# Sorting edges: bucket counts shared with ScalarE, and the first 66 columns numbered in one piece

**Trace summary.** The page is one execution under the profiler, slowest core; times in us unless marked ns, Lnnn a source line. Parts: engine busy times, 40 slices in busy tenths (PEclk is TensorE's granted clock), DMA queues, the critical chain, the costliest instruction groups (busy, mean ns, idle before and its releaser), DMA issues. The chain is left out here.

```text
span 9068.7 us, 123548 instructions
## 1 busy us (share of the span) xinstructions
PE 4697.6 (52%) x20876; PEld 3508.6 (39%) x20877; DVE 4011.0 (44%) x13532; ACT 1857.8 (20%) x5323; POOL 6476.7 (71%) x6615
## 2 busy tenths in 40 slices
PE   0000046555555556796666663455555555465556
PEld 0000035444444444443444443344444444354444
DVE  7786045555411112434777774222222222355555
ACT  0000000000100001122666662000000000155555
POOL 2777777777677776676777775777777777477774
PEclk9999986887777777897888886677777777755556
DMA  1001045555333334234444442333343333533334
GB/s 51 2 2 39 2 125 155 154 154 144 116 107 104 104 103 105 75 139 152 115 115 114 116 109 67 96 104 104 104 104 104 104 104 104 138 80 80 78 80 93
DMA packets 446765, 895.37 MB, mean 99 GB/s; under 512 B 148470, under 2 KB 265076, under 8 KB 439540
## 3 DMA queue, kind: packets, MB, share of 16 engines
q0 software_dynamic: 276352, 607.67, 26.1%
q1 hardware_dynamic: 169972, 282.76, 9.4%
HBM read 767.63 MB, written 108.83 MB: 97 GB/s over the span
## 5 line engine op out<-in xcount | busy, mean ns | idle before, releaser
L573 POOL DMA_INDIRECT g_rows<-h,g_idx x1664 | 1613.9, 970 | 539.2 <-issue 505.6
L573 POOL DMA_INDIRECT l2d_rows<-support,l2d_idx x1664 | 1595.8, 959 | 514.8 <-issue 506.2
L647 PE MATMUL l2d_part<-l2d_rows,l2d_hot 128*128 128x256 f32 x3328 | 1213.3, 544 | 908.8 <-DMA l2d_rows<-support,l2d_idx 905.9
L647 PE MATMUL g_part<-g_rows,g_hot 128*128 128x257 f32 (+1 forms) x3328 | 1197.9, 538 | 907.5 <-DMA g_rows<-h,g_idx 901.6
L647 PEld LDWEIGHTS l2d_part<-l2d_rows,l2d_hot 128*128 128x128 f32 x3328 | 928.6, 286 | 1193.9 <-issue 990.9
L647 PEld LDWEIGHTS g_part<-g_rows,g_hot 128*128 128x128 f32 x3328 | 916.0, 282 | 1157.4 <-issue 958.1
L217 POOL DMA_INDIRECT rec_dst<-so_rec_ring,so_addr_ring x781 | 779.4, 998 | 385.7 <-issue 240.2
L1110 POOL DMA_INDIRECT k_x<-l_rows,l1a_idx x832 | 850.7, 1022 | 280.0 <-issue 233.4
L1110 POOL DMA_INDIRECT k_x<-l_rows,l3a_idx x832 | 809.2, 973 | 331.8 <-issue 235.9
L1247 PE MATMUL l1a_part<-k_x,l1a_hot 128*128 128x264 f32 x1664 | 638.2, 507 | 436.4 <-ACTq L1158 326.2
L1247 PE MATMUL l3a_part<-k_x,l3a_hot 128*128 128x130 f32 x1664 | 567.4, 482 | 388.9 <-DVEq L1443 190.9
(11 more groups left out here) (428 smaller groups left out, 8080.9 us busy)
## 6 DMA issues: line engine op xcount, KB each, us to landing
g_keyrow<-edge_keys SPq DMA_DIRECT2D x104, 512.0 KB, 4.1
l_rows<-l1p_out SPq DMA_DIRECT2D x49, 1056.0 KB
g_rows<-h,g_idx POOLq DMA_INDIRECT x1664, 2.8
l1a_local_row<-edge_locals SPq DMA_DIRECT2D x52, 512.0 KB
l2d_rows<-support,l2d_idx POOLq DMA_INDIRECT x1664, 2.7
l3a_local_row<-edge_locals SPq DMA_DIRECT2D x52, 512.0 KB
k_x<-l_rows,l1a_idx POOLq DMA_INDIRECT x832
k_x<-l_rows,l3a_idx POOLq DMA_INDIRECT x832
```

Of the source, the lines that this page charges most:

```text
L573: pool.indirect_dma_start(out=rows[:, j, u, 0:width], out_offset=None, in_=table, in_offset=bass.IndirectOffsetOnAxis(ap=idx[:, j, u:u + 1 ...
L647: nc.tensor.matmul(flat(part[:, bass.ds((buckets[u] + n * NB) % RUNS, 1), 0:cols]), hot[:, j, u, :], rows[:, j, u, 0:cols], start=False, s ...
```

**Starting point.**

| what | us |
|---|---|
| median of 3 runs | 9084.28 (9073.94 to 9090.14) |
| the profiled execution | 9070.5 |
| its span | 9068.7 |
| ScalarE's first copy to the ring | 147.14 |
| first scatter / last scatter on GpSimd | 148.37 / 1168.92 |
| reload of the sorted records issued | 1170.98 |

**Reference program.**

```
edge_index = jnp.stack([src, dst])
h = jnp.maximum(_layernorm(x, axis=-1), 0.0)
x = x + _L0_gnn_ref(h, ..., edge_index)
# inside: nbr_sum = jax.ops.segment_sum(x[src], dst, num_segments=n)
#         deg = jax.ops.segment_sum(jnp.ones(...), dst, num_segments=n)
```

**Modification.** Four things, all in `sort_edges`.

1. In `place(0, ...)` VectorE counts 25 buckets (0 to 24) by compares, written out rather than in a loop. For the others ScalarE makes 25 sign passes over `bucket` (against the boundaries 24.5 to 48.5, given as a bias per partition in `edge`), each summed into a column of `above`. The difference of two neighbouring sums, halved, is a bucket's count. Two semaphores, `buckets_made` and `compared`, pass the work over and back. The signs themselves go to a part of `todo`. `place(1, ...)` counts as before.
2. The first front is now 66 columns and has a way of its own, `number_first`: one compare of all 49 buckets with 66 columns (`many`, 49 x 66), `start` added to the first column of each bucket, one scan over all 3234 elements that `goes` (zero at each bucket's first column) restarts, one product with the matches, one sum over the buckets.
3. The fronts are `((0, 6), (6, 18), (18, 42), (42, NSG))`: 66, 132, 264 and 320 columns.
4. `many` and the signs are kept in `todo`, so its clearing and the copy of `spare` move behind `tile_buckets(0, ...)`. At the start stand the making of `edge` and `goes` instead.

```diff
-FRONTS = ((0, 9), (9, 27), (27, 49), (49, NSG))
+FRONTS = ((0, 6), (6, 18), (18, 42), (42, NSG))
+BY_VECTOR = 25
...
+        FIRST = FRONTS[0][1] * SG
+        lent = todo[:, :, :].rearrange("p t f -> p (t f)")
+        many = lent[:, 0:NB * FIRST].bitcast(F32).rearrange("p (b n) -> p b n", n=FIRST)
+        signs = lent[:, NB * FIRST:NB * FIRST + CE].bitcast(BF16)[:, 0:CE]
...
+                act.wait_ge(buckets_made, 1)
+                for j in range(NB + 1 - BY_VECTOR):
+                    nc.scalar.activation(signs[:, :], bucket[:, :], ACT.Sign, bias=edge[:, j:j + 1], accum_out=above[:, j:j + 1])
+                    act.drain()
+                act.drain().then_inc(compared, 1)
                 act.wait_ge(placed, 1)
...
-                nc.vector.memset(todo[:, :, :], 0)
+                nc.vector.tensor_scalar(edge[:, :], c.iota[:, BY_VECTOR:NB + 1], -1.0, 0.5, ALU.mult, ALU.add)
+                nc.vector.memset(goes[:, :, :], 1.0)
+                dve.drain()
+                nc.vector.memset(goes[:, :, 0:1], 0.0)
                 dve.wait_ge(iota_made, 2)
-                dve.drain()
-                nc.vector.tensor_copy(todo[:, :, 4], spare[:, :])
...
+                    if k == 0:
+                        dve.drain().then_inc(buckets_made, 1)
+                        for b in range(BY_VECTOR):
+                            nc.vector.tensor_scalar(matchb[:, b % U, :], bucketb[:, :], c.iota[:, b:b + 1], 0.0,
+                                                    ALU.is_equal, ALU.add, accum_out=cnt[:, b:b + 1])
+                            if b % U == U - 1:
+                                dve.drain()
+                        dve.wait_ge(compared, 1)
+                        nc.vector.tensor_tensor(above[:, 0:NB - BY_VECTOR], above[:, 0:NB - BY_VECTOR],
+                                                above[:, 1:NB + 1 - BY_VECTOR], ALU.subtract)
                         dve.drain()
+                        nc.vector.tensor_scalar(cnt[:, BY_VECTOR:NB], above[:, 0:NB - BY_VECTOR], 0.5, None, ALU.mult)
...
+                def number_first(a, b):
+
+                    nc.vector.tensor_tensor(many[:, :, :], bucket[:, a:b].rearrange("p (o n) -> p o n", o=1).broadcast_to([P, NB, b - a]),
+                                            c.iota[:, 0:NB].rearrange("p (b o) -> p b o", o=1).broadcast_to([P, NB, b - a]), ALU.is_equal)
+                    dve.drain()
+                    nc.vector.tensor_copy(lead[:, :], many[:, :, 0])
+                    dve.drain()
+                    nc.vector.tensor_tensor(many[:, :, 0], lead[:, :], start[:, :], ALU.add)
+                    dve.drain()
+                    nc.vector.tensor_tensor_scan(runs[:, :, :].rearrange("p b n -> p (b n)"), goes[:, :, :].rearrange("p b n -> p (b n)"),
+                                                 many[:, :, :].rearrange("p b n -> p (b n)"), 0.0, ALU.mult, ALU.add)
+                    dve.drain()
+                    nc.vector.tensor_copy(many[:, :, 0], lead[:, :])
+                    nc.vector.tensor_copy(start[:, :], runs[:, :, b - a - 1])
+                    dve.drain()
+                    nc.vector.tensor_tensor(runs[:, :, :], runs[:, :, :], many[:, :, :], ALU.mult)
+                    dve.drain()
+                    nc.vector.reduce_sum(pos[:, a:b], runs[:, :, :].rearrange("p b n -> p n b"), AX_X)
+                    dve.drain()
+                    split_places(a, b)
...
                 place(0, rec)
                 for first, end in FRONTS:
                     a, b = first * SG, CE if end == NSG else end * SG
-                    number(a, b)
+                    (number if first else number_first)(a, b)
                     row(addr[:, a:b], P, a, b)
                     dve.drain().then_inc(placed, 1)
                 tile_buckets(0, by_dst)

+                nc.vector.memset(todo[:, :, :], 0)
+                dve.drain()
+                nc.vector.tensor_copy(todo[:, :, 4], spare[:, :])
+                dve.drain()
                 dve.wait_ge(alpha_in, 16)
```

More of the change, by code:

```diff
@@ L179, in sort_edges @@
         alpha_in = box.sem("alpha_in")
+        FIRST = FRONTS[0][1] * SG
+        lent = todo[:, :, :].rearrange("p t f -> p (t f)")
+        many = lent[:, 0:NB * FIRST].bitcast(F32).rearrange("p (b n) -> p b n", n=FIRST)
+        signs = lent[:, NB * FIRST:NB * FIRST + CE].bitcast(BF16)[:, 0:CE]
+        runs = box.sb("runs", [P, NB, FIRST])
+        goes = box.sb("goes", [P, NB, FIRST], BF16)
+        lead = box.sb("lead", [P, NB])
+        edge = box.sb("edge", [P, NB + 1 - BY_VECTOR])
+        above = box.sb("above", [P, NB + 1 - BY_VECTOR])
+        buckets_made, compared = box.sem("buckets_made"), box.sem("compared")
         with nc.Block() as block:
@@ L295, in place @@
                     dve.drain()
-                    with nc.vector.Fori(0, NI) as i:
-                        for u in range(U):
-                            nc.vector.tensor_scalar(matchb[:, u, :], bucketb[:, :], c.iota[:, bass.ds(i * U + u, 1)], 0.0,
-                                                    ALU.is_equal, ALU.add, accum_out=cnt[:, bass.ds(i * U + u, 1)])
-                        dve.drain()
+                    if k == 0:
[8 more added lines that the diff above has]
+                                                above[:, 1:NB + 1 - BY_VECTOR], ALU.subtract)
+                        dve.drain()
+                        nc.vector.tensor_scalar(cnt[:, BY_VECTOR:NB], above[:, 0:NB - BY_VECTOR], 0.5, None, ALU.mult)
+                    else:
+                        with nc.vector.Fori(0, NI) as i:
+                            for u in range(U):
+                                nc.vector.tensor_scalar(matchb[:, u, :], bucketb[:, :], c.iota[:, bass.ds(i * U + u, 1)], 0.0,
+                                                        ALU.is_equal, ALU.add, accum_out=cnt[:, bass.ds(i * U + u, 1)])
+                            dve.drain()
                     dve.drain().then_inc(counted, 1)
@@ L342, in number, with split_places @@
                             dve.drain()
+                    split_places(a, b)
+                def split_places(a, b):
                     nc.vector.tensor_copy(posi[:, a:b], pos[:, a:b])
```

**Outcome.**

| | median of the runs (us) | first scatter | last scatter | last scatter to the end |
|---|---|---|---|---|
| before | 9084.60 (9073.94 to 9090.14) | 148.37 | 1168.92 | 7899.8 |
| predicted | 9012.3 (8998 to 9029) | 75.5 | near 1097 | unchanged |
| after | 9022.03 (9008.76 to 9024.31) | 76.30 | 1107.25 | 7899.8 |

A forecast was written before the change was run, and what follows sets the result against it. GpSimd's stretch of 782 scatters, begun only after count and first front, was taken to set the sort's end. Gains 22.6 + 50.3 less 0.9 made 72.0 us, 9084.3 to 9012.3; range 8998 to 9029.

The forecast's parts named there:

- The bound: Sort: it ends 1021 us after the first scatter starts, so time taken off the 148 us before it comes off the whole.
- Part 1, the count: Bucket count shared by VectorE and ScalarE: next work starts at 47.0 instead of 69.67 us, 22.6 us gained.
- Part 2, the first front: Numbering of the first front in one piece: 21.2 us instead of 71.27, 50.3 us gained.
- the row with a step: L286, step of 20 bytes, 1.548 us for 782 elements: used to price the sum over buckets at 5.9 us.
- Part 3, what is moved: Clearing of todo and copy of spare rows, moved beside the scatter: 0.9 us lost, the copy's own length at most.
- the bound of 4.4: Upper loss in us from the moved work if the long memset also held GpSimd; left out because a memset has no input.
- Part 4, the new fronts: Fronts of 6, 12, 24 and 29 groups: second front ready 3.8 us before GpSimd runs dry, nothing lost.
- keeps its rhythm: GpSimd's scatters in the sort: assumed to continue at 1.31 us each on average, so an earlier start gains one for one.
- ScalarE's sign passes: Bucket count: 0.92 us a pass, period 1.08; as upper bound 40 us for 25 passes, 13 us more, 9025; no chance given.
- no other wait held the first scatter: Start of the sort: rival that GpSimd's wait for written padding holds the first scatter, nothing gained, 9084 us; chance 0.02.
- the matmuls of the first attention stage: Behind the sort: rival that TensorE gets a lower clock, 0.47 us more per matmul, total 9200 us; chance 0.03.
- The starved case: After the first front: GpSimd runs dry because the second is ready 10.9 us late, total 9023 us; chance 0.12.

The follow-up runs named there:

- second profiles: The kernels before and after, unchanged, profiled again on one chip: 7907.9 and 7905.0 us behind the last scatter, time ratio 0.9928.
- the probe: Changed kernel plus added operations that leave the result unchanged: sums at several steps, and 40 of each operation kind beside scatters; scatters average 967 ns beside predicated copies, 1232 beside scans.

**Why the prediction was right, and where 10 us went.**

- **The bound** was right: the sort's end is the first scatter plus the scatters' stretch, and all behind it moved along with it, 7899.8 us long in both (7899.8 to 7907.9 with the second profiles).
- **Part 1, the count** (22.6 us): the copy that stood at 69.67 starts at 47.77, 21.9 earlier. The sign pass was taken at 0.92 us with a period of 1.08 and is 0.95 with 1.11; 25 x 0.03 are the missing 0.7 or so. ScalarE ended last, as forecast.
- **Part 2, the first front** (50.3 us): 21.4 us against 21.2. Compare and product took 3.53 (3.50), the scan 6.89 (6.97), the sum over buckets 6.18 (5.9). The prediction speaks of seven operations; there are eight, four long and four short, and its sum counts them all. (Its range takes the most that this part can gain as 52.9 where Part 2 has 52.7, which moves the bound by 0.2 us.) Taking the row with a step rather than the dense rate was right: the probe shows 3.52 for the dense sum, 2.66 us less. By the page SBUF — State Buffer of the Trainium skill, "Door 1: The DMA port swizzle", lines of 16 bytes decide; the probe agrees, with nothing lost at steps of 1 and 2 floats, a part at 3 and all of it at 4 and above.
- **Part 3, what is moved** (0.9 us lost): three scatters beside the memset took 0.97 us each, so it holds nothing. The copy, 1.11 us long, held one for 0.23 us. The whole stretch from the last front to the end of the second sort's numbering took 0.9 us more than before, but the rest of it isn't the copy's: 0.2 fell to a scatter beside the tables (1.31 us, 1.09 before), and the others met the second sort's operations at other points of time, some longer and some shorter (one beside the bucket numbers took 1.32 before and 1.05 now). That the 0.9 came out is luck; the bound of 4.4 was rightly left out.

```profile
395.78 3.52 DVE L466 MEMSET so_todo<- 128x4160 int32 x1 [0.82 <-issue]
396.24 0.97 POOL L228 DMA_INDIRECT rec_dst<-so_rec_ring,so_addr_ring  x1 [0.30 <-issue]
...
399.38 1.11 DVE L468 COPY so_todo<-so_spare 128x832 int32<-128x832 int32 x1
400.05 1.20 POOL L228 DMA_INDIRECT rec_dst<-so_rec_ring,so_addr_ring  x1 [0.30 <-issue]
```

- **Part 4, the new fronts** ("nothing lost") is the step that failed. It asked only whether GpSimd would starve, and it doesn't: the second front took 79.4 us (78.7 forecast). The 67th scatter, at 162.48, finds its ring filled since 156.88. What it assumed without saying how it knew was that GpSimd "keeps its rhythm" whatever the widths. The earlier trace rows gave one average, 1.31 us a scatter, for one set of widths; the widths were then changed. In the kernel before, the loops of 198, 242 and 243 columns happened to meet the scatters just outside the part of the scan that holds them; at 132, 264 and 320 columns they meet it inside. The price is 10.2 - 0.9, some 9.4 us, for which the prediction has no term. The first scatter came 0.8 us later than forecast, most of it Part 1's, and 0.1 is left over: together the 10.3 us by which 61.7 falls short of 72.0.
- The row that would have warned was there: the earlier trace rows show a scatter of 3.27 us beside VectorE's work, and I priced only the moved copy by it. The page GPSIMD Engine Reference of the Trainium skill, "1. Specifications", names VectorE instructions in a two-port mode or with two SBUF inputs as a source of contention; I held it against the memset and not against the scan of `onesw` and `match`, whose place beside the scatters the new widths changed. The scan with its ones in PSUM, which gives the 10 us back, agrees with the second half of that rule. The compares and copies with one SBUF input that hold scatters could fall under the first half; no run here shows in which mode they ran.
- **The rivals**: GpSimd didn't starve, ScalarE's sign passes stayed near the estimate, no other wait held the first scatter, and the matmuls of the first attention stage took 506 ns (507 in the earlier trace rows). The starved case had named 9023, near the 9022.0 measured, but its second wait of 11 us isn't there; the time came out near it for another reason. The hold was in no rival and no bound: the time lies within the range because the upper end had been set by other cases.

That the predicated copy is innocent is shown by its probe: its 17 scatters begin all over it, three of them begin 0.12 to 0.19 us into a copy and end only 0.64 to 0.71 after it, and all take 0.96 to 0.98. There is no measurement of the loop without it.

**What to carry to other kernels.**

An engine that is the bound can be slowed without any wait, by longer instructions of its own: before you assume that it keeps its rhythm, compare its busy time and mean per instruction, not only its idle time. When you change the length of a loop on VectorE that runs beside a stream of indirect DMAs, its rounds may lock into step with them, so that a cost of 0.2 us comes back on every one; a width is then luck. Where a constant operand of such a loop can be read from PSUM, that takes most of the luck out of it (here 10.4 us of 1031). And a mean over scatters doesn't tell whether an operation holds them: look at what their ends line up with.

**What the runs showed of the hardware.**

- A scatter (an indirect DMA issued by GpSimd, 0.97 us) that begins between 0.1 us after the start of a VectorE scan with both inputs in SBUF and 0.2 us before its end ends 0.76 to 0.78 us after the scan: 45 of 45 in the kernel after. One that begins earlier or later in the scan takes 0.97. With one input in PSUM none of 39 is held.
- Rounds and scatters fall into step: at 264 columns two rounds of 2.02 us take as long as three scatters, of which one is held (3 x 1.27 + 0.23 = 4.04); at 122 columns one round of 1.45 us as long as one held scatter.
- Two SBUF inputs aren't all. Operations with one SBUF input that held a scatter: the dense float32 compare of 264 columns (13 of 14 in the probe end 0.84 us after a compare) and the copy of 832 integers at a step of 20 bytes (0.76 us after: 400.05 + 1.20 against 399.38 + 1.11). Not held were the 17 scatters beside the predicated copy, all beside memsets, those beside the sum over buckets, and 30 beside the bf16 compares that also sum.
- The hold goes both ways: a compare that meets a scatter in its last 0.44 to 0.49 us takes 0.54 to 0.59 us instead of 0.36 and ends 0.10 us after the scatter (eight in the third front of the kernel with its ones in PSUM).
- A step of 16 bytes or more costs VectorE some 0.86 us for 400 floats instead of 0.57 (12 bytes: 0.68), for sums and additions alike; from there to 32 bytes, the largest step tried at this length, it stays at 0.85 to 0.87.
